# Cross attention and routed FFN on eight cores: fp32 products on row groups in place of float32r pairs, small products moved, weights loaded in pairs of chunks

## The chip, the cores and the metric

One Trainium2 chip, one program on all 8 cores; each core takes 256 of the 2048 tokens and loads its own copy of all weights. The metric is the device time of the slowest core in microseconds (us).

## The reference

`x` is (4, 512, 1024), the context (4, 64, 1024), all weights 1024 by 1024, everything fp32:

```python
x = x + tanh(g_xattn[0]) * xattn(layernorm(x), ctx)
x = x + tanh(g_ffn[0]) * ffn(layernorm(x))
# xattn(text, features):
Q = text @ Wq.T + bq;  K = features @ Wk.T + bk
attended = softmax(Q @ K.T / sqrt(1024)) @ features
# ffn(xf):                      gate_w, in and out scales are (8, 1024)
routing = softmax(xf @ gate_w.T)
out = ((xf * (routing @ in_channel_scale)) @ sign(weight).T) * (routing @ out_channel_scale) + bias
```

## The kernel before

A core holds its 256 tokens as two tiles of 128 rows (`t` is 0 or 1). 1024 columns are eight chunks of 128. Each engine has its own list of instructions, written out by hand in the order in which it is to run; semaphores (one for each kind of result) are the only link between them. The order of the list is therefore the schedule.

Stages of TensorE (PE), in its order:

1. `keep_warm` (L721): 5 products of a bf16 filler, then 8 transposes of the context (L733), then 5 more fillers.
2. The small products (L737 to L747), ahead of everything else: the gates spread over the partitions (L740); `bq` and `bk` each turned into columns by 8 products of one row and one column (L742, L744); `gate_w` turned (L746).
3. K = ctx Wk (`products`, L749, run at L809). For each chunk c of the contraction: two sides (banks 4 and 5) times two halves of 256 columns. The stationary operand has 64 columns, and the two halves of a side go to PSUM partitions 0 to 63 and 64 to 127. `k_between` puts other work ahead of a chunk: the centred context turned (L781) at c = 4, x tile 0 turned (L774) at c = 5, context times context and gates (L789) at c = 6.
4. K copied out and turned (`turn_rows`, L761), `bk` added by VectorE on the way back (`turned_k`, L539), then K Wq in the same form (L820), with `bias_of_k` (L796) at c = 3. Its weights arrive as `wq_sb`. Copied out and turned again.
5. `scores(0)` (L827), softmax, `attend(0)` (L872), routing, `in_scales(0)` (L860), `out_scales(0)` (L896), then the FFN of tile 0 with the same steps of tile 1 in its gaps, then the FFN of tile 1 (L899 to L908).

`attend`, `in_scales` and `out_scales` are products with 64 or 8 useful rows of contraction. They run in float32r with all 128 rows: an operand is split into a rounded part and the rest, and the parts stand in different rows or in a second product. The split costs an ACT copy and a DVE subtraction for each operand: `ctx_split` (L382, L522), `scale_split` (L398, L536), `att_hi` and `att_lo` (L427, L592), `routeT` (L438, L634). One `in_scales` or `out_scales` of a tile is two products of 512 columns, one `attend` four.

SP issues every large load (L305 to L319), in order: context, wk chunks 0 to 2, x tile 0, the two scale tables four times each (they wait for the zeros of GpSimd, L334), wk chunks 3 to 6, wk chunk 7 in two sides of 256 KB, the same for wq, x tile 1. The FFN weight goes into the memory of wk and so waits for `k_made` (L317). A chunk is 512 KB with a semaphore of its own. ACT issues the small loads: gates, `bq`, `bk` and, last, `gate_w` (L372). ACT also makes the signs of the FFN weight (L455 to L465), at fixed places between its other work.

Of the kernel before, what the change touches and what calls it, by code (L numbers as in the profile page):

```python
# [19 lines left out]
def gated_cross_attention_and_routed_ffn(nc, x_rows, ctx_rows, g_xattn, g_ffn, wq_rows, bq_cols, wk_cols, bk,  # L20
# [12 lines left out]
    P = 128  # L33
    T, D = x_rows.shape
# [9 lines left out]
    GRP = 32  # L44
    EPS = 1e-5
    ROOT_D = float(D) ** 0.5
    WARM, WARM_LATER = 5, 5
# [15 lines left out]
    with ctx:  # L63
# [13 lines left out]
        ctx_split = sb("ctx_split", [P, D], f32r)  # L77
# [10 lines left out]
        bT = sb("bT", [P, 2, CH])  # L88
# [3 lines left out]
        scale_raw = sb("scale_raw", [P, 2, D])  # L92
        scale_split = sb("scale_split", [P, 2, D], f32r)
# [8 lines left out]
        low_rows = sb("low_rows", [P, 1])  # L102
# [9 lines left out]
        att_raw = sb("att_raw", [NC, NT, P])  # L112
        att_hi = sb("att_hi", [P, NT, P], f32r)
        att_lo = sb("att_lo", [P, NT, P], f32r)
        route = sb("route", [P, NT, 4, GRP])
        routeT = sb("routeT", [P, NT, P], f32r)
# [21 lines left out]
        rsum4 = sb("rsum4", [P, NT])  # L138
        rrec4 = sb("rrec4", [P, NT])
# [46 lines left out]
        pool_zeros = sem("pool_zeros")  # L186
        scale_zero = sem("scale_zero")
# [3 lines left out]
        small_ready = sem("small_ready")  # L191
# [8 lines left out]
        ctx_hi = sem("ctx_hi")  # L200
        ctx_lo = sem("ctx_lo")
# [3 lines left out]
        scale_hi = sem("scale_hi")  # L205
        scale_ready = sem("scale_ready")
        low_rows_ready = sem("low_rows_ready")
# [3 lines left out]
        kT_ready = sem("kT_ready")  # L211
# [19 lines left out]
        att_raw_ready = sem("att_raw_ready")  # L231
        att_hi_ready = sem("att_hi_ready")
        att_lo_ready = sem("att_lo_ready")
# [7 lines left out]
        route_hi = sem("route_hi")  # L241
        route_lo = sem("route_lo")
# [43 lines left out]
        def _(sp):  # L286
# [31 lines left out]
            load_chunks(w_raw, w_cols, w_loaded, range(CH))  # L318
# [9 lines left out]
        def _(pool):  # L328
# [5 lines left out]
            nc.gpsimd.memset(scale_raw[:, :, :], 0.0).then_inc(scale_zero, 1)  # L334
            nc.gpsimd.memset(neg_half[:, :], -0.5)
            nc.gpsimd.memset(route[:, :, :, :], 0.0).then_inc(pool_zeros, 1)

            pool.wait_ge(pool_zeros, 1)
# [28 lines left out]
        def _(act):  # L367
# [10 lines left out]
            act.wait_ge(small_ready, 2)  # L378
            nc.scalar.activation(tgates[:, :], gates[:, :], ACT.Tanh).then_inc(tanh_ready, 1)  # L379
            nc.scalar.activation(bq_wide[:, :, :], bT[:, 0, :].unsqueeze(2).to_broadcast([P, CH, P]), ACT.Copy).then_inc(bq_wide_ready, 1)  # L380
            act.wait_ge(cc_ready, 1)
            nc.scalar.activation(ctx_split[:, :], ctx_sb[:, :], ACT.Copy).then_inc(ctx_hi, 1)  # L382
# [11 lines left out]
            def scales_high(n):  # L394

                act.wait_ge(scale_loaded[n], 16 * 4)
                act.wait_ge(low_rows_ready, 4)
                nc.scalar.activation(scale_split[:, n, :], scale_raw[:, n, :], ACT.Copy, scale=low_rows[:, 0:1]).then_inc(scale_hi, 1)  # L398
# [12 lines left out]
            act.wait_ge(cbias_made, 1)  # L411
# [12 lines left out]
            def weights_high(t):  # L424
                act.wait_ge(attT_made, t + 1)
                nc.scalar.activation(att_raw[:, t, :], small(t)[HI, TURNED:TURNED + P], ACT.Copy).then_inc(att_raw_ready, 1)
                nc.scalar.activation(att_hi[:, t, :], small(t)[:, TURNED:TURNED + P], ACT.Copy).then_inc(att_hi_ready, 1)  # L427

            def exp_route(t):

                act.wait_ge(logit_ready, t + 1)
                act.wait_ge(rstd1_ready, t + 1)
                nc.scalar.activation(route[:, t, :, 0:E], logit_less[:, t, :].unsqueeze(1).to_broadcast([P, 4, E]),
                                     ACT.Exp, scale=rstd1[:, t:t + 1], accum_out=rsum4[:, t:t + 1]).then_inc(rexp_ready, 1)

            def route_high(t):
                act.wait_ge(routeT_made, t + 1)
                nc.scalar.activation(routeT[:, t, :], small(t)[:, TURNED:TURNED + P], ACT.Copy).then_inc(route_hi, 1)  # L438
# [16 lines left out]
            def signs(pieces):  # L455

                for i in pieces:
                    c, h = i // 2, i % 2
                    act.wait_ge(w_loaded[c], 16)
                    nc.scalar.activation(signT[:, c, half(h)], w_raw[:, c, half(h)], ACT.Sign).then_inc(sign_ready, 1)  # L460

            def whole_signs(cs):
                for c in cs:
                    act.wait_ge(w_loaded[c], 16)
# [5 lines left out]
            weights_high(0)  # L470
# [4 lines left out]
            route_high(0)  # L475
# [4 lines left out]
            weights_high(1)  # L480
# [5 lines left out]
            route_high(1)  # L486
# [6 lines left out]
        def _(dve):  # L493
# [12 lines left out]
            for i in range(4):  # L506
                nc.vector.memset(low_rows[i * GRP:(i + 1) * GRP, :], float(i % 2)).then_inc(low_rows_ready, 1)
            dve.wait_ge(ctxT_made, 2)
            nc.vector.tensor_copy(ctxT[:, chunks(1), :], turned(bank[3])).then_inc(ctxT_ready[1], 1)
            dve.wait_ge(small_made, 1)  # L510
            nc.vector.tensor_copy(gates[:, :], bank[6][:, 0:2]).then_inc(small_ready, 1)  # L511
            nc.vector.tensor_copy(bT[:, :, :], bank[6][:, 8:8 + 2 * CH].rearrange("p (b c) -> p b c", c=CH)).then_inc(small_ready, 1)  # L512
            nc.vector.tensor_scalar(gatesT, bank[6][:, 64:64 + CH * E].rearrange("p (c e) -> p c e", e=E), ROOT_D, None,
                                    ALU.mult).then_inc(gwT_ready, 1)
# [6 lines left out]
            dve.wait_ge(ctx_hi, 1)  # L521
            nc.vector.tensor_tensor(ctx_split[LO, :], ctx_sb[LO, :], ctx_split[LO, :].bitcast(f32), ALU.subtract).then_inc(ctx_lo, 1)  # L522
# [10 lines left out]
            def scales_low(n):  # L533

                dve.wait_ge(scale_hi, n + 1)
                nc.vector.tensor_tensor(scale_split[:, n, :], scale_raw[:, n, :], scale_split[:, n, :].bitcast(f32),  # L536
                                        ALU.subtract).then_inc(scale_ready, 1)

            def turned_k(side):  # L539

                dve.wait_ge(k_turned, side + 1)
# [465 lines left out]
```

## Time and profile before

| | us |
|---|---|
| three runs, median (lowest, highest) | 77.95 (77.42, 78.25) |
| the profiled execution, its own time | 77.92 |
| span from its first to its last instruction, core 7, the slowest | 76.1 |
| spans of the cores 0 to 7 | 74.5, 74.5, 73.9, 75.7, 75.2, 73.6, 74.2, 76.1 |
| PE busy, core 7 | 65.2 |

The profiled execution is longer than its span by 1.8 us, which lie outside the instructions. Times in the prediction are those of core 7 from the start of its span unless a core is named. An fp32 product is two instructions in the records (so x32 is 16 products), a float32r product or a transpose is one.

### The profile page before, as it was taken

How to read it: one execution, taken by the hardware profiler on the slowest of the kernel's cores; microseconds unless marked ns; L12 is line 12 of the kernel's file. 1: busy time of each engine (PE TensorE's matmuls, PEld its weight loads, DVE VectorE, ACT ScalarE, POOL GpSimd, SP SyncE). 2: the span in 40 equal slices, each digit the busy share in tenths (PEclk: the TensorE clock that was granted, in tenths of full speed). 3: DMA queues.
4: the chain of work that ended last, by engine and by line, in shares of the span. 5: the costliest groups of instructions: out<-in, count | busy, mean ns of one | idle time of the engine just before them, and what ended most of it. 6: DMA issues, size and time to landing. Idle time of an engine off the chain costs nothing.

```text
span 76.1 us, 1198 instructions; the slowest of 8 cores (73.6 to 76.1 us)
## 1 busy us (share of the span) xinstructions
PE 65.2 (86%) x404; PEld 48.8 (64%) x404; DVE 35.7 (47%) x105; ACT 28.0 (37%) x57; POOL 9.9 (13%) x15
## 2 busy tenths in 40 slices
PE   2959189999999999389999893989999999999920
PEld 0252089998565679055966382877767788789910
DVE  4002000003949450830000669966969896897540
ACT  0525000001450796200000406977998884160000
POOL 5800000000000300000000020200002996000000
PEclk9999999999999999999999999999999999999996
DMA  0798999999999999999999999620000000025322
GB/s 0 202 235 263 295 263 237 170 261 402 386 377 325 288 288 332 295 340 335 362 323 332 340 364 340 258 121 26 0 0 0 13 0 0 0 79 197 138 69 69
DMA packets 5645, 15.84 MB, mean 208 GB/s; under 512 B 638, under 2 KB 1918, under 8 KB 5640
## 3 DMA queue, kind: packets, MB, share of 16 engines
q1 hardware_dynamic: 5616, 15.73, 65.5%
q10 hardware_dynamic: 24, 0.04, 0.3%
q8 instruction: 3, 0.05, 0.2%
q14 instruction: 2, 0.02, 0.1%
HBM read 14.72 MB, written 1.05 MB: 207 GB/s over the span
## 4 chain that ended last, share of the span: by engine, by line
PE 70%; DMA 10%; ACT 7%; DVE 6%; ACTq 2%; issue 1%
PE bank L906 20%; PE bank L756 20%; DMA gw<-in_gate_w 10%; PE bank L742 5%; PE bank L744 4%; PE bank L827 4%; PE bank L796 3%; PE bank L883 2%; ACT signT L460 2%; DVE scale_split L536 2%; ACT scale_split L398 2%; PE bank L860 1%; PE bank L774 1%; PE bank L872 1%; PE bank L896 1%
## 5 line engine op out<-in xcount | busy, mean ns | idle before, releaser
L756 PE MATMUL bank<-wk_sb,kqgT 128*64 128x256 f32 x64 | 10.5, 483 | 0.0
L906 PE MATMUL bank<-signT,aT_hi 128*128 128x512 f32 (+1 forms) x40 | 9.9, 357 | 0.0
L906 PE MATMUL bank<-signT,aT_lo 128*128 128x512 f32 (+1 forms) x40 | 9.8, 354 | 0.0
L756 PEld LDWEIGHTS bank<-wk_sb,kqgT 128*64 128x64 f32 x64 | 5.9, 175 | 3.0 <-issue 2.4
L756 PE MATMUL bank<-wq_sb,kT 128*64 128x256 f32 x64 | 7.3, 382 | 0.3 <-DVE kT L543 0.3
L906 PEld LDWEIGHTS bank<-signT,aT_hi 128*128 128x128 f32 x40 | 6.5, 188 | 1.3 <-issue 0.2
L906 PEld LDWEIGHTS bank<-signT,aT_lo 128*128 128x128 f32 x40 | 6.5, 189 | 0.9
L460 ACT ACTIVATE signT<-wk_sb 128x512 fp32r<-128x512 f32 x12 | 7.0, 623 | 0.0
L341 POOL TENSOR_TENSOR rstd<-var_x,neg_half 128x1 f32<-128x1 f32 x2 | 1.2, 600 | 41.1 <-DVE var_x L531 41.1
L756 PEld LDWEIGHTS bank<-wq_sb,kT 128*64 128x64 f32 x64 | 4.4, 137 | 2.6 <-DVE kT L543 0.5
L511 DVE COPY gates<-bank 128x2 f32<-128x2 f32 x1 | 0.2, 159 | 12.2 <-PE bank L746 12.2
L724 PE MATMUL bank<-filler 128*128 128x512 bf16 x10 | 4.6, 629 | 1.5 <-DVE filler L504 1.5
L364 POOL TENSOR_TENSOR wq_sb<-xc,bias_wide 128x1024 f32<-128x1024 f32 x2 | 4.9, 2430 | 1.2 <-DVE bias_wide L662 1.1
L742 PE MATMUL bank<-ones,bq_row 1*128 1x1 f32 x16 | 4.7, 360 | 0.0
L827 PE MATMUL bank<-kqgT,xcT 128*128 128x136 f32 x32 | 4.4, 282 | 0.2 <-DVE kqgT L564 0.2
L379 ACT ACTIVATE tgates<-gates 128x2 f32<-128x2 f32 x1 | 0.2, 204 | 11.9 <-DVE bT L512 11.9
L742 PEld LDWEIGHTS bank<-ones,bq_row 1*128 1x128 f32 x16 | 4.6, 331 | 0.0
L827 PEld LDWEIGHTS bank<-kqgT,xcT 128*128 128x128 f32 x32 | 4.1, 190 | 0.6 <-issue 0.4
L744 PE MATMUL bank<-ones,bk_row 1*128 1x1 f32 x16 | 4.5, 347 | 0.0
L562 DVE COPY rows_sb<-bank 128x256 f32<-128x256 f32 x1 | 0.4, 425 | 8.5 <-PE bank L756 8.5
L536 DVE TENSOR_TENSOR scale_split<-scale_raw,scale_split 128x1024 fp32r<-128x1024 f32 x2 | 2.5, 1226 | 3.7 <-ACT scale_split L398 3.7
L744 PEld LDWEIGHTS bank<-ones,bk_row 1*128 1x128 f32 x16 | 4.2, 318 | 0.0
(117 smaller groups left out, 101.0 us busy)
## 6 DMA issues: line engine op xcount, KB each, us to landing
wk_sb<-in_w_cols SPq DMA_DIRECT2D x8, 512.0 KB, 14.0
wk_sb<-in_wk_cols SPq DMA_DIRECT2D x7, 512.0 KB, 10.0
wq_sb<-in_wq_rows SPq DMA_DIRECT2D x7, 512.0 KB, 15.5
x_sb<-in_x_rows SPq DMA_DIRECT2D x2, 512.0 KB, 14.4
out_y<-wq_sb SPq DMA_DIRECT2D x3, 256.0 KB, 2.1
wk_sb<-in_wk_cols SPq DMA_DIRECT2D x2, 256.0 KB, 12.5
wq_sb<-in_wq_rows SPq DMA_DIRECT2D x2, 256.0 KB, 17.1
bias_wide<-in_ffn_bias SPq DMA_DIRECT2D x1, 512.0 KB, 17.2
```

The lines of the kernel that those rows point to most:

```text
L364: nc.gpsimd.tensor_tensor(x1b[:, t, :], xc[:, t, :], bias_wide[:, :], ALU.add).then_inc(x1b_ready, 1)
L398: nc.scalar.activation(scale_split[:, n, :], scale_raw[:, n, :], ACT.Copy, scale=low_rows[:, 0:1]).then_inc(scale_hi, 1)
L460: nc.scalar.activation(signT[:, c, half(h)], w_raw[:, c, half(h)], ACT.Sign).then_inc(sign_ready, 1)
L536: nc.vector.tensor_tensor(scale_split[:, n, :], scale_raw[:, n, :], scale_split[:, n, :].bitcast(f32), ALU.subtract).then_inc(scale_ready, 1)
L724: nc.tensor.matmul(bank[b][:, :], filler[:, 0:P], filler[:, :], start=True, stop=True)
L742: nc.tensor.matmul(bank[6][:, 8 + c:9 + c], bq_row[0:1, :].rearrange("a (p c) -> a c p", c=CH)[:, c, :], ones[0:1, 0:1], start=True, stop= ...
L744: nc.tensor.matmul(bank[6][:, 8 + CH + c:9 + CH + c], bk_row[0:1, c * P:(c + 1) * P], ones[0:1, 0:1], start=True, stop=True)
L756: last = nc.tensor.matmul(bank[banks[side]][half_ * NC:(half_ + 1) * NC, 0:COLS], rows_T[:, c, :], src[:, c, columns(half_, side)], start= ...
L796: last = nc.tensor.matmul(bank[4][:, 0:NC], bq_wide[:, c, :], kT[:, c, :], start=(c == 0), stop=(c == CH - 1))
L827: last = nc.tensor.matmul(small(t)[:, 0:SW], xcT[:, t, c, :], kqgT[:, c, :], start=(c == 0), stop=(c == LAST))
L883: last = nc.tensor.transpose(b[:, (c - first) * P:(c - first + 1) * P], a_rows[:, t, c * P:(c + 1) * P], ident[:, :])
L906: last = nc.tensor.matmul(b[:, 0:width], (aT_hi, aT_lo)[i][:, t, c, :], signT[:, c, first:first + width], start=(c == 0 and i == 0), stop= ...
```

## The change

- `attend`, `in_scales` and `out_scales` become plain fp32 products. The operand for columns 0 to 511 lies in partitions from 0 on, that for columns 512 to 1023 in partitions from 64 on, and each half is one product with 64 (attend) or 8 (scales) rows of contraction. All splits go, with their ACT copies, DVE subtractions, memsets and semaphores. The scale tables need 4 small loads, not 8, and no zeros ahead of them.
- The small products leave the front. Gates and `gate_w` are done at c = 5 of K; `bk` is added to K in PSUM by four products with one row (`add_bk`); `bq` is turned into columns at c = 3 of K Wq (`spread_bq`), and `bias_of_k` goes from c = 3 to c = 5.
- x tile 0 is turned after K, half before and half after the turning of K. The copy of side 1 of K goes from DVE to ACT. `context_products` goes from c = 6 to c = 7.
- `out_scales(0)` is no longer split around `turn_input(0, 0)` and `(0, 1)`, and `attend(1)` no longer around `route_turn(1)`.
- 7 and 6 fillers, not 5 and 5.
- Loads: chunks come two at a time in transfers of 1 MB with one semaphore for both (wk 1+2, 3+4, 5+6; wq 0+1, 2+3, 4+5; the FFN weight 0+1, 2+3, 4+5, 6+7); wk 0, wk 7, wq 6 and wq 7 stay single. x tile 0 comes behind wk 3+4, the scale tables behind wq 0+1 and wq 2+3.

The core of the diff (deletions of the splits, of the old block of small products and of renamed semaphores are left out):

```diff
-    WARM, WARM_LATER = 5, 5
+    WARM, WARM_LATER = 7, 6
+    RR = NC + E
...
+            def load_pairs(dst, src, loaded, firsts):
+                for c in firsts:
+                    sp.dma_start(dst[:, c:c + 2, :], src[c * P:(c + 2) * P, :].rearrange("(c p) d -> p c d", p=P)).then_inc(loaded[c + 1], 16)
...
             def load_scales(n, src):
-                for g in range(4):
-                    sp.dma_start(scale_raw[g * GRP:g * GRP + E, n, :], src).then_inc(scale_loaded[n], 16)
+                for h in range(2):
+                    sp.dma_start(scale_rows[h * NC:h * NC + E, n, :], src[:, half(h)]).then_inc(scale_loaded[n], 16)
 
             sp.dma_start(ctx_sb[HI, :], ctx_rows).then_inc(ctx_loaded, 16)
-            load_chunks(wk_sb, wk_cols, wk_loaded, range(0, 3))
+            load_chunks(wk_sb, wk_cols, wk_loaded, range(0, 1))
+            load_pairs(wk_sb, wk_cols, wk_loaded, (1, 3))
             load_x(0)
-            sp.wait_ge(scale_zero, 1)
+            load_pairs(wk_sb, wk_cols, wk_loaded, (5,))
+            load_sides(wk_sb, wk_cols, wk_loaded)
+            load_pairs(wq_sb, wq_rows, wq_loaded, (0,))
             load_scales(0, in_scale)
+            load_pairs(wq_sb, wq_rows, wq_loaded, (2,))
             load_scales(1, out_scale)
-            load_chunks(wk_sb, wk_cols, wk_loaded, range(3, LAST))
-            load_sides(wk_sb, wk_cols, wk_loaded)
-            load_chunks(wq_sb, wq_rows, wq_loaded, range(0, LAST))
+            load_pairs(wq_sb, wq_rows, wq_loaded, (4,))
+            load_chunks(wq_sb, wq_rows, wq_loaded, range(6, LAST))
             load_sides(wq_sb, wq_rows, wq_loaded)
             load_x(1)
 
             sp.wait_ge(k_made, SIDES)
-            load_chunks(w_raw, w_cols, w_loaded, range(CH))
+            load_pairs(w_raw, w_cols, w_loaded, range(0, CH, 2))
...
             centre_second(0)
+            act.wait_ge(gates_ready, 1)
+            nc.scalar.activation(tgates[:, :], gates[:, :], ACT.Tanh).then_inc(tanh_ready, 1)
             act.wait_ge(ccT_made, 1)
             nc.scalar.activation(ccT[:, :, :], bank[3][:, :].rearrange("p (c n) -> p c n", n=NC), ACT.Copy).then_inc(ccT_ready, 1)
-            scales_high(0)
-            turned_x(0, (0, 1))
             act.wait_ge(cc_made, 1)
             nc.scalar.activation(cc_sb[:, 1:], bank[2][HI, 0:GC], ACT.Copy).then_inc(cc_copied, 1)
-            scales_high(1)
 
             act.wait_ge(k_made, 2)
             nc.scalar.activation(rows_sb[:, COLS:], bank[K_BANKS[1]][:, 0:COLS], ACT.Copy).then_inc(k_rows[1], 1)
+            turned_x(0, (0,))
+            act.wait_ge(k_turned, 2)
+            nc.scalar.activation(on_side(kT, 1), turned_side(1), ACT.Copy).then_inc(kT_ready[1], 1)
+            turned_x(0, (1,))
+            act.wait_ge(bq_ready, 1)
+            nc.scalar.activation(bq_wide[:, :, :], bqT[:, :].unsqueeze(2).to_broadcast([P, CH, P]), ACT.Copy).then_inc(bq_wide_ready, 1)
...
-                nc.scalar.activation(att_raw[:, t, :], small(t)[HI, TURNED:TURNED + P], ACT.Copy).then_inc(att_raw_ready, 1)
-                nc.scalar.activation(att_hi[:, t, :], small(t)[:, TURNED:TURNED + P], ACT.Copy).then_inc(att_hi_ready, 1)
+                nc.scalar.activation(att[:, t, :], small(t)[:, TURNED:TURNED + P], ACT.Copy).then_inc(att_ready, 1)
...
-                    act.wait_ge(w_loaded[c], 16)
+                    act.wait_ge(w_loaded[c | 1], 16)
...
+            dve.wait_ge(small_made, 1)
+            nc.vector.tensor_copy(gates[:, :], bank[6][:, 0:2]).then_inc(gates_ready, 1)
+            nc.vector.tensor_scalar(gatesT, bank[6][:, 64:64 + CH * E].rearrange("p (c e) -> p c e", e=E), ROOT_D, None,
+                                    ALU.mult).then_inc(gwT_ready, 1)
             dve.wait_ge(tanh_ready, 1)
-            nc.vector.tensor_scalar(tg_root[:, :], tgates[:, 1:2], 16.0 * ROOT_D, None, ALU.mult)
-            scales_low(0)
-            scales_low(1)
+            nc.vector.tensor_scalar(tg_root[:, :], tgates[:, 1:2], 4.0 * ROOT_D, None, ALU.mult)
             dve.wait_ge(k_made, 1)
             nc.vector.tensor_copy(rows_sb[:, 0:COLS], bank[K_BANKS[0]][:, 0:COLS]).then_inc(k_rows[0], 1)
-            for side in range(SIDES):
-                turned_k(side)
+            dve.wait_ge(k_turned, 1)
+            nc.vector.tensor_copy(on_side(kT, 0), turned_side(0)).then_inc(kT_ready[0], 1)
+            dve.wait_ge(bq_made, 1)
+            nc.vector.tensor_copy(bqT[:, :], bank[K_BANKS[1]][:, 0:CH]).then_inc(bq_ready, 1)
...
-            def products(rows_T, src, loaded, banks, made, between):
+            def small_products():
+                pe.wait_ge(ones_ready, 1)
+                pe.wait_ge(small_loaded, 64)
+                pe.wait_ge(gw_loaded, 16)
+                nc.tensor.matmul(bank[6][:, 0:2], ones[0:1, :], gate_row[0:1, :], start=True, stop=True)
+                for c in range(CH):
+                    last = nc.tensor.transpose(bank[6][:, 64 + c * E:64 + (c + 1) * E], gw[:, c * P:(c + 1) * P], ident[0:E, 0:E])
+                last.then_inc(small_made, 1)
+
+            def add_bk():
+                for side in range(SIDES):
+                    for half_ in range(2):
+                        nc.tensor.matmul(bank[K_BANKS[side]][half_ * NC:(half_ + 1) * NC, 0:COLS], ones[0:1, 0:NC],
+                                         bk_row[0:1, columns(half_, side)], start=False, stop=False)
+
+            def spread_bq():
+                for c in range(CH):
+                    last = nc.tensor.matmul(bank[K_BANKS[1]][:, c:c + 1], bq_row[0:1, :].rearrange("a (p c) -> a c p", c=CH)[:, c, :],
+                                            ones[0:1, 0:1], start=True, stop=True)
+                last.then_inc(bq_made, 1)
+
+            def products(rows_T, src, loaded, paired, banks, made, between):
                 for c in range(CH):
                     between(c)
                     for side in range(SIDES):
                         if c == LAST or side == 0:
-                            pe.wait_ge(loaded[c + side], 16)
+                            pe.wait_ge(loaded[paired.get(c, c) + side], 16)
...
-                    turn_x(0, (0, 1))
-                if c == 6:
+                    small_products()
+                    add_bk()
+                if c == 7:
                     context_products()
 
-            products(ctxT, wk_sb, wk_loaded, K_BANKS, k_made, k_between)
+            products(ctxT, wk_sb, wk_loaded, {c: c + 1 for c in (1, 3, 5)}, K_BANKS, k_made, k_between)
+            turn_x(0, (0,))
             pe.wait_ge(cc_copied, 1)
+            turn_rows(0, k_rows, k_turned)
             pe.wait_ge(ccT_ready, 1)
-            turn_rows(k_rows, k_turned)
+            turn_rows(1, k_rows, k_turned)
+            turn_x(0, (1,))
 
             def kq_between(c):
                 if c in (0, PER_SIDE):
-                    pe.wait_ge(kT_ready, c // PER_SIDE + 1)
+                    pe.wait_ge(kT_ready[c // PER_SIDE], 1)
                 if c == 3:
+                    spread_bq()
+                if c == 5:
                     bias_of_k()
 
-            products(kT, wq_sb, wq_loaded, KQ_BANKS, kq_made, kq_between)
-            turn_rows(kq_rows, kq_turned)
+            products(kT, wq_sb, wq_loaded, {c: c + 1 for c in (0, 2, 4)}, KQ_BANKS, kq_made, kq_between)
+            turn_rows(0, kq_rows, kq_turned)
+            turn_rows(1, kq_rows, kq_turned)
...
+                pe.wait_ge(scale_loaded[0], 16 * 2)
+                pe.wait_ge(routeT_ready, t + 1)
                 for h in range(2):
                     pe.wait_ge(x1_ready, 2 * t + h + 1)
-                    if h == 0:
-                        pe.wait_ge(route_hi, t + 1)
-                        pe.wait_ge(route_lo, t + 1)
-                    nc.tensor.matmul(pair(t)[h][:, :], routeT[:, t, :], scale_split[:, 0, half(h)], start=True, stop=True).then_inc(is_made, 1)
+                    nc.tensor.matmul(pair(t)[h][:, :], routeT[rows_of(h, E), t, :], scale_rows[rows_of(h, E), 0, :],
+                                     start=True, stop=True).then_inc(is_made, 1)
 
             def attend(t, halves):
 
-                pe.wait_ge(ctx_lo, 1)
-                pe.wait_ge(att_hi_ready, t + 1)
-                pe.wait_ge(att_lo_ready, t + 1)
+                pe.wait_ge(cc_ready, 1)
+                pe.wait_ge(att_ready, t + 1)
                 for h in halves:
                     if t == 1:
 
                         pe.wait_ge((aT_lo_ready, osr_ready)[h], h + 1)
-                    for i, part in enumerate((att_hi[:, t, :], att_lo[:, t, :])):
-                        last = nc.tensor.matmul(pair(t)[h][:, :], part, ctx_split[:, half(h)], start=(i == 0), stop=(i == 1))
-                    last.then_inc(rows_made, 1)
+                    nc.tensor.matmul(pair(t)[h][:, :], att[rows_of(h, NC), t, :], ctx_sb[rows_of(h, NC), half(h)],
+                                     start=True, stop=True).then_inc(rows_made, 1)
...
-                    nc.tensor.matmul(out_scales_bank(t, h)[:, :], routeT[:, t, :], scale_split[:, 1, half(h)], start=True, stop=True)\
+                    nc.tensor.matmul(out_scales_bank(t, h)[:, :], routeT[rows_of(h, E), t, :], scale_rows[rows_of(h, E), 1, :], start=True, stop=True)\
                       .then_inc(os_made, 1)
...
-            out_scales(0, (0,))
+            out_scales(0, (0, 1))
             turn_input(0, 0)
             turn_input(0, 1)
-            out_scales(0, (1,))
...
-            attend(1, (0,))
             route_turn(1)
-            attend(1, (1,))
+            attend(1, (0, 1))
```

## Rows read from the trace of the kernel before

**Rows 1.** The page of the profile: its first line.
```profile
span 76.1 us, 1198 instructions; the slowest of 8 cores (73.6 to 76.1 us)
```

**Rows 2.** The chain that ended last, core 7: start us, us, what.
```profile
2.32 7.44 DMA gw<-in_gate_w
...
10.44 0.46 PE bank L742 x2
10.89 0.43 PE bank L744 x2
...
17.49 0.86 PE bank L746 x8
18.35 6.21 PE bank L756 x32
24.56 0.64 PE bank L781 x8
25.20 1.01 PE bank L756 x8
...
28.25 0.93 PE bank L789 x15
...
33.21 2.81 PE bank L756 x24
36.02 1.93 PE bank L796 x16
...
42.03 0.44 DVE rows_sb L562
```

**Rows 3.** Busy time by stretch, core 7: stretch, engines, granted clock, DMA share, GB/s.
```profile
0.00:11.00 11.00, 6.76 (x24) 3.24 (x24) 1.23 (x7) 2.72 (x3) 2.73 (x9) 1.00 0.80 210
0.00:16.60 16.60, 12.36 (x49) 8.84 (x49) 1.23 (x7) 2.72 (x3) 2.73 (x9) 1.00 0.86 209
0.00:18.20 18.20, 13.96 (x60) 10.44 (x60) 1.23 (x7) 2.72 (x3) 2.73 (x9) 1.00 0.87 225
0.00:30.90 30.90, 26.66 (x156) 18.80 (x156) 8.74 (x25) 9.41 (x13) 3.38 (x10) 1.00 0.93 271
0.00:34.00 34.00, 28.15 (x168) 19.79 (x170) 10.74 (x28) 9.79 (x14) 3.38 (x10) 1.00 0.94 275
```

**Rows 4.** Issues under way at 2.7, 8.2 and 16.9 us, core 7: us to landing last.
```profile
wk_sb<-in_wk_cols SPq DMA_DIRECT2D x1, 512.0 KB, 8.5
...
wk_sb<-in_wk_cols SPq DMA_DIRECT2D x1, 512.0 KB, 10.0
...
wq_sb<-in_wq_rows SPq DMA_DIRECT2D x1, 512.0 KB, 14.0
```

**Rows 5.** Issue under way at 20.0 us, core 4 (the same wq chunk 3).
```profile
wq_sb<-in_wq_rows SPq DMA_DIRECT2D x1, 512.0 KB, 13.7
```

**Rows 6.** The chain that ended last, core 5, 8 to 12 us.
```profile
8.58 0.47 PE bank L742 x2
9.05 0.22 PE bank L744 x2
```

**Rows 7.** The chain that ended last, core 7, from the scores on.
```profile
43.56 2.10 PE bank L827 x16
...
47.37 0.16 ACT att_raw L426
...
51.83 0.56 PE bank L860 x2
...
56.30 0.37 PE bank L846 x2
...
58.73 0.47 PE bank L872 x2
...
61.22 0.46 PE bank L860 x2
...
66.76 0.47 PE bank L896 x2
```

More of the change, by code:

```diff
@@ L111, in gated_cross_attention_and_routed_ffn @@
         e2 = sb("e2", [P, NT, 2, NC])
[L112 to L116, printed above, removed]
+        att = sb("att", [P, NT, P])
+        route = sb("route", [P, NT, 2 * NC])
+        routeT = sb("routeT", [RR, NT, P])
         xgc = sb("xgc", [P, NT, GC])
@@ L137, in gated_cross_attention_and_routed_ffn @@
         rmax = sb("rmax", [P, NT])
-        rsum4 = sb("rsum4", [P, NT])
-        rrec4 = sb("rrec4", [P, NT])
+        rsum2 = sb("rsum2", [P, NT])
+        rrec2 = sb("rrec2", [P, NT])
         rfin = sb("rfin", [P, NT])
@@ L190, in gated_cross_attention_and_routed_ffn @@
         small_made = sem("small_made")
-        small_ready = sem("small_ready")
+        gates_ready = sem("gates_ready")
+        bq_made = sem("bq_made")
+        bq_ready = sem("bq_ready")
         gwT_ready = sem("gwT_ready")
@@ L210, in gated_cross_attention_and_routed_ffn @@
         k_turned = sem("k_turned")
-        kT_ready = sem("kT_ready")
+        kT_ready = [sem(f"kT_ready{side}") for side in range(SIDES)]
         cbias_made = sem("cbias_made")
@@ L377, in _ @@
             nc.scalar.activation(ctx_sb[LO, :], ctx_sb[HI, :], ACT.Copy).then_inc(ctx_twice, 1)
[L378 to L382, printed above, removed]
             def centre_second(t):
@@ L432, in exp_route, with route_turned @@
                 act.wait_ge(rstd1_ready, t + 1)
-                nc.scalar.activation(route[:, t, :, 0:E], logit_less[:, t, :].unsqueeze(1).to_broadcast([P, 4, E]),
-                                     ACT.Exp, scale=rstd1[:, t:t + 1], accum_out=rsum4[:, t:t + 1]).then_inc(rexp_ready, 1)
-            def route_high(t):
+                act.wait_ge(pool_ready, 1)
+                twice = route[:, t, :].rearrange("p (h n) -> p h n", n=NC)[:, :, 0:E]
+                nc.scalar.activation(twice, logit_less[:, t, :].unsqueeze(1).to_broadcast([P, 2, E]),
+                                     ACT.Exp, scale=rstd1[:, t:t + 1], accum_out=rsum2[:, t:t + 1]).then_inc(rexp_ready, 1)
+            def route_turned(t):
                 act.wait_ge(routeT_made, t + 1)
-                nc.scalar.activation(routeT[:, t, :], small(t)[:, TURNED:TURNED + P], ACT.Copy).then_inc(route_hi, 1)
+                nc.scalar.activation(routeT[:, t, :], small(t)[0:RR, TURNED:TURNED + P], ACT.Copy).then_inc(routeT_ready, 1)
             def input_high(t, pieces):
@@ L531, in statistics @@
                 nc.vector.tensor_scalar(var_x[:, t:t + 1], stats_x[:, t, 1:2], EPS, float(D), ALU.add, ALU.mult).then_inc(var_ready, 1)
[L533 to L541, printed above, removed]
-                bias = on_side(bT[:, 1, :].unsqueeze(2), side).to_broadcast([P, 2, PER_SIDE, NC])
-                nc.vector.tensor_tensor(on_side(kT, side), turned_side(side), bias, ALU.add).then_inc(kT_ready, 1)
             def centre_first(t):
@@ L630, in add_attention @@
                                                in1=xc[:, t, half(h)], op0=ALU.mult, op1=ALU.add).then_inc(x1_ready, 1)
-            def route_low(t):
-                dve.wait_ge(route_hi, t + 1)
-                nc.vector.tensor_tensor(routeT[LO, t, :], small(t)[LO, TURNED:TURNED + P], routeT[LO, t, :].bitcast(f32),
-                                        ALU.subtract).then_inc(route_lo, 1)
             def scale_input(t, i):
@@ L735, in _ @@
             keep_warm(WARM_LATER, 7)
-            pe.wait_ge(ones_ready, 1)
-            pe.wait_ge(small_loaded, 64)
-            pe.wait_ge(gw_loaded, 16)
-            nc.tensor.matmul(bank[6][:, 0:2], ones[0:1, :], gate_row[0:1, :], start=True, stop=True)
-            for c in range(CH):
-                nc.tensor.matmul(bank[6][:, 8 + c:9 + c], bq_row[0:1, :].rearrange("a (p c) -> a c p", c=CH)[:, c, :], ones[0:1, 0:1],
-                                 start=True, stop=True)
-                nc.tensor.matmul(bank[6][:, 8 + CH + c:9 + CH + c], bk_row[0:1, c * P:(c + 1) * P], ones[0:1, 0:1], start=True, stop=True)
-            for c in range(CH):
-                last = nc.tensor.transpose(bank[6][:, 64 + c * E:64 + (c + 1) * E], gw[:, c * P:(c + 1) * P], ident[0:E, 0:E])
-            last.then_inc(small_made, 1)
-            def products(rows_T, src, loaded, banks, made, between):
+            def small_products():
[17 more added lines that the diff above has]
+            def products(rows_T, src, loaded, paired, banks, made, between):
                 for c in range(CH):
@@ L759, in products, with turn_rows @@
                             last.then_inc(made, 1)
-            def turn_rows(ready, made):
-                for side in range(SIDES):
-                    pe.wait_ge(ready[side], 1)
-                    for i in range(PER_SIDE):
-                        k = side * PER_SIDE + i
-                        last = nc.tensor.transpose(bank[TURN_BANKS[side]][:, i * P:(i + 1) * P], rows_sb[:, k * P:(k + 1) * P], ident[:, :])
-                    last.then_inc(made, 1)
+            def turn_rows(side, ready, made):
+                pe.wait_ge(ready[side], 1)
+                for i in range(PER_SIDE):
+                    k = side * PER_SIDE + i
+                    last = nc.tensor.transpose(bank[TURN_BANKS[side]][:, i * P:(i + 1) * P], rows_sb[:, k * P:(k + 1) * P], ident[:, :])
+                last.then_inc(made, 1)
             def turn_x(t, halves):
```

78 lines of the change are left out of this document (22 added, 56 removed).

## The prediction

> **What bounds the kernel now.** I read the page first (one span, one slowest core [rows 1]), then the chain that ended last, because the busy shares average over unlike stages. The chain in its first 18 us is not arithmetic: it waits for `gate_w`, the last small load, until 9.75 us, and then PE does 16 products of one column by one row at about 0.45 us each and 8 small transposes, to 18.35 us [rows 2]. K takes until 31 us, K Wq until 42.03 us. From the scores on the chain is nearly all PE; from 42.03 us to the end are 76.1 - 42.0 = 34.1 us.
>
> Second view: the stretches with their GB/s, since taking 8.5 us off the front helps only if the weights are there. The DMA share is 0.80 by 11 us and 0.93 by 31 us: the loads run without a gap, and K stands in their shade. Multiplied out, core 7 has moved 2.31 MB by 11.0 us, 3.47 by 16.6, 4.10 by 18.2, 8.37 by 30.9 and 9.35 by 34.0 [rows 3]. Third view: landings. wk chunk 2 (issued at about 2.4 us) lands at 10.9, chunk 3 (8.15) at 18.2, wq chunk 3 (16.9) at 30.9 [rows 4]. In order of issue these are bytes 1.84, 3.15 and 7.34 million (a chunk is 0.524 MB, context and scale tables 0.26 each, x 0.524). So a transfer lands when 0.5 to 1.0 MB more than its place in the order has been moved. That rule gives the landings of the new order.
>
> **The front and K.** Nothing now stands between the fillers and K but wk chunk 0. Of wk 3+4 the place is 0.26 + 5 x 0.524 = 2.88 MB, with a lead of 0.6 that is 3.48 MB: 16.6 us. wk 5+6 (place 4.46, behind x): 5.4 MB, 21.6 us (from the 0.39 MB per us between the two stretches around it). wk 7: 5.98 MB, 23.2 us. wq 2+3 (7.11 + 1.0 = 8.11): 30.0 us. wq 4+5 (8.19 + 1.0): 33.6 us. I keep the measured byte curve; 0.19 MB less of scale tables is in the places.
>
> PE from 16.6 us. The first 32 records of K ran in 6.21 us, 1.55 a chunk, the next in 1.01 [rows 2], and the granted clock reads 1.00 in both; ahead of the slow ones PE had been idle or on one-column products, so this is the 1.2 GHz level against 2.4. In the new kernel PE waits for transfers between chunks 0, 2 and 4, so I charge chunks 3 and 4 the slow price: 1.55 + 0.64 (context turned, L781) + 1.55, gates (one product, as L742) 0.5 and `gate_w` 0.86, `add_bk`, four products of the form of one chunk, 1.0 to 1.55, take 1.25: 23.0 us. Chunks 5 and 6 are there (21.6): 2 x 1.01. `context_products` 0.93, chunk 7 1.01: 27.0 us. Half of x turned 0.5 (the 8 transposes at L774 take about one chunk's time), two transposes of K 0.22, the copy of kT 0.45 (L562, of the same size, took 0.44): K Wq starts at 28.2, not 33.2 us. Cover: the copies of x by ACT lie beside this and are due only for the scores.
>
> **K Wq.** Chunks 0 and 1 end at 30.1, chunk 2 (landed at 30.0) at 31.0. Then `spread_bq`. This is the term that I find against the change: one bq product costs 0.46 us here [rows 2], and on core 5, where the bk product beside it ran at 0.22 instead of 0.43, the bq product still cost 0.47 [rows 6]. It doesn't get cheaper with the clock, so eight are 3.7 us, and they have been moved from the front, where they stood beside the loads, to a place where PE may no longer be waiting for anything. 34.7 us. Chunks 3 and 4 (landed at 33.6) 1.9: 36.6; `bias_of_k` 1.93: 38.5; its operand `bq_wide`, made by DVE and ACT after 34.7, has the 1.9 us of two chunks for it, which is four times the 0.44 of a copy of a quarter its size, so it is in time. Chunks 5 to 7, 2.8 (24 records took 2.81): 41.3 us, and side 0, which starts the copy, at 40.9. Before: 42.03. So K starts some ten us earlier, K Wq five, and **1.1 us are gained** at its end. Bounds: if K runs at the fast price and `add_bk` at 1.0, K Wq starts at 26.8, but chunk 2 still waits until 30.0: 40.8. If the loads come 1.3 us earlier too, 39.6 (gain 2.4). If PE falls to the slow level in the bq products, as it did in the same products before [rows 2, 6], chunks 3 and 4 and `bias_of_k` lengthen by some 2 us: 42.9.
>
> **Which core.** The metric is the slowest core, and the change makes the start of each depend on its loads instead of `gate_w`. Core 4's wq chunk 3, issued at 19.9 us, lands at 33.6 [rows 5], 2.7 us after core 7's. That cost nothing before. With it, chunk 2 ends at 33.6 and side 0 at 43.5, 1.5 us later than before. One core of eight was so late; the tables it may be due to get smaller. I take a quarter of the 2.6 us between the two ends, +0.6.
>
> **Row groups.** Where the trace has no product on row groups, I bound it. An fp32 product on 64 stationary columns, two beside each other in column groups, took 2.81 us for 12 products of 256 columns, 0.47 a pair, so a pair of 512 columns is 0.90 to 0.94 if row groups overlap as column groups do, and 1.9 if they don't; eight fp32 products over all rows of 136 columns took 2.10 [rows 2, 7], which is the same 1.9 ns a column. I take the pair as overlapping, since its halves write different banks. Entering costs something: `sums`, 64 rows and 73 columns, costs 0.37 us between products of 128 rows [rows 7] where its columns are worth 0.13; I take 0.1 of it and 0.24 as the upper end. So a pair is 1.0 (0.9 to 1.15; 1.9 without overlap). It replaces: `in_scales` 0.56 and 0.46, `out_scales` 0.47 twice, `attend` 0.94 twice (L872 x2 is one half) [rows 7]. Added: 0.44 + 0.54 + 2 x 0.53 + 2 x 0.06 = 2.2 us, all on the chain, since PE has no gap there. Against it: one ACT copy in the weights (`att_raw`, 0.16 on the chain [rows 7]) and subtractions on DVE that others hide already (the in_scales wait ends with the scores on PE, not with `routeT`). **Net +2.0 us** (1.3 to 2.5; +7 without overlap).
>
> A rule that speaks against the change stands in the Trainium skill (TensorEngine Tiling (Array Packing), Key Properties): to change the tiling mode the array drains, while tiles in one mode run in parallel. The 0.37 us of `sums` agree with a drain of a tenth or two. By the rule without my trace the six pairs would each carry a drain going in and one coming out, nearer to my upper end.
>
> **Loads of the FFN weight.** A sign of chunk 0 now waits for chunk 1 too. Before, the first sign ran 4 us after wk's place was refilled, so the pairing costs 0; if the loads came 4 us later than K asks, it would be late first and hold x tile 1 behind it on ACT. SP issues half as many transfers; with a DMA share near 1.0 its issue is not the limit, so 0 there too.
>
> **Sum.** 76.1 - 1.1 + 0.6 + 2.0 = 77.6 for the span, and 1.8 outside it: 79.4 us, against 77.92 of the profiled execution, which is the median (77.95) within 0.1. I say 79.3.
>
> **Rivals.** (1) The other side: the loads come earlier and the clock holds. The stretch from 11 to 16.6 us moved only 1.16 MB, 0.21 per us, against 0.34 later; if that dip came from the eight scale transfers, it goes. Place: wq 2+3 lands at 28.7, side 0 ends at 39.6 (-2.4), row pairs +1.3: 77.92 - 1.1 = 76.8 us. It decides from the point where side 0 of K Wq ends before 39.3 (40.0 with the pairs at +1.3). For it: the dip. Against it: the share was 1.0 in the dip, so no transfer was missing, and eight cores must all be early. Chance 0.22. (2) Transfers of 1 MB move faster as such. By what the chain shows, PE is bound by `spread_bq` once wq 2+3 is there, so loads earlier by a tenth (3 us at 30) leave K Wq to start at 26.8 and run through in 8.8 + 3.7 us: side 0 at 39.3, -2.7, +2.0: 77.2. For it: nothing in rows 3, all whose transfers are of one size. Chance 0.08. This is a rule of the Trainium skill (DMA: Bandwidth & Descriptors, Bandwidth): batch to 1 MiB or more for at least three quarters of the peak. (3) The row groups don't overlap: +7 in place of +2.0, 84.4 us. Against it: the column groups do. Chance 0.07. (4) The clock falls in `spread_bq` on the slowest core: +2.0, 81.3 us. For it: the bk products were at 0.22 us on core 5 and are at 0.43 on core 7, both after quiet stretches [rows 2, 6]. Against it: here chunks of full products stand before and behind. Chance 0.13. My forecast has 0.50.
>
> **Numbers.** Range 76.7 to 81.9: from the first rival to the fourth, with the late core. A measurement here can tell about 1%. Faster by over 1% (below 77.2): 0.24, from rivals 1 and half of 2. Within 1%: 0.18. Slower: 0.58.
>
> **What would show it.** After: K Wq's chunk 2 ends near 31 us and PE is then on the bq products for 3.7 us; its side 0 copy at 41; waits for wk and wq loads, none for `gate_w`; pairs of row-group products starting within some ns of each other and costing 1.0 on the chain; DVE and ACT busy less by some 5 us each with nothing gained from it. Wrong if `spread_bq` costs less than 2 us, if the pairs cost 0.5, or if the end of K Wq is before 39.

## The result, and the profile after

The changed kernel takes 85.22 us (median of 4 runs, 84.58 to 86.51), the kernel before 77.69 (4 runs, 77.17 to 78.25). The ratio is 1.094, with an interval from 1.082 to 1.106. I forecast 79.3, range 76.7 to 81.9: the direction is right, the size is not, and the time lies 3.3 us above the range. Either kernel has executions in which the cores of a die are slowed by some per cent; ratios with an interval leave these out, and where too few others are left, the fastest run is given. The profile is of the slowest of the four runs (86.51 us), so what follows leans on what all cores share.

First the page of the changed kernel: its first line, PE's, and the clock in 40 slices (tenths of full speed).

```profile
span 84.7 us, 1166 instructions; the slowest of 8 cores (78.8 to 84.7 us)
...
PE 75.2 (89%) x407; PEld 49.9 (59%) x407; DVE 31.2 (37%) x93; ACT 25.1 (30%) x53; POOL 8.1 (10%) x14
...
PEclk9999997555555999995559999997599999999999
```

PE is busy 10 us longer than before, with about as many instructions (407 for 404). The clock row has three dips: in K, in K Wq, and where the FFN begins. Three stretches of core 7 (the column behind POOL is the granted clock):

```profile
14.00:28.00 14.00, 14.00 (x81) 8.90 (x81) 2.55 (x9) 1.64 (x4) 0.65 (x1) 0.52 0.99 329
28.00:45.00 17.00, 17.00 (x103) 12.97 (x100) 1.02 (x3) 3.13 (x6) 0.00 (x0) 0.80 1.01 340
45.00:60.00 15.00, 13.30 (x80) 8.53 (x75) 9.88 (x37) 8.03 (x22) 1.10 (x2) 0.94 0.16 45
```

The last two of them before the change:

```profile
28.00:45.00 17.00, 15.08 (x136) 10.95 (x133) 5.36 (x12) 3.03 (x7) 0.00 (x0) 1.00 1.01 336
45.00:60.00 15.00, 13.48 (x76) 10.59 (x75) 11.78 (x50) 12.21 (x33) 2.49 (x4) 1.00 0.29 110
```

A 0.50 is the level of 1.2 GHz, 1.00 that of 2.4. Then the chain that ended last, the lines that answer to [rows 2] and [rows 7]:

```profile
2.45 11.32 DMA wk_sb<-in_wk_cols
...
13.82 1.98 PE bank L722 x8
...
22.01 3.61 PE bank L722 x16
25.62 1.79 PE bank L754 x15
27.42 1.03 PE bank L722 x8
...
29.91 2.74 PE bank L722 x24
32.65 3.89 PE bank L711 x16
36.54 2.41 PE bank L722 x16
38.94 3.61 PE bank L761 x16
42.55 3.35 PE bank L722 x20
...
45.92 0.44 DVE rows_sb L533
...
47.45 2.11 PE bank L799 x16
...
52.56 1.06 PE bank L844 x4
...
55.55 1.06 PE bank L833 x4
56.61 0.43 PE bank L799 x2
57.04 1.06 PE bank L868 x4
58.09 0.90 PE bank L855 x4
...
59.09 2.05 PE bank L878 x4
```

Read from the top. The front is gone: `gate_w` is no longer in the chain, and chunks 3 and 4 of K start at 13.8 us. But K then costs 1.8 to 2.0 us a chunk up to 25.6, more than the 1.55 that I had read as the slow price [rows 2], and K Wq starts at 29.9, only 3.3 us before its old start. Its three first chunks run at 0.91 each, without a wait. The bq products take 3.89 us, and behind them `bias_of_k` takes 3.61 where it took 1.93. Side 0 of K Wq is copied at 45.9, not 42.0. From there to the end are 38.8 us, not 34.1. So core 7 lost 3.9 us before the copy and 4.7 behind it, 8.6 in all.

The other cores are alike in form. The copy of K Wq is in the chain at 42.6, 40.6, 40.0, 43.8, 41.6, 46.3 (there the copy of side 1), 41.0 and 45.9 us on cores 0 to 7 (40.5, 40.4, 39.8, 41.7, 41.3, 39.7, 40.1, 42.0 before). In the stretch from 28 to 45 us the clock's mean is under 1.00 on all eight, as it is from 45 to 60 us; before, both were 1.00 on all eight. In the later stretch the fall starts behind the two pairs of 8 rows on seven cores; on core 5 it is only the end of the fall in K Wq, and its clock is 1.00 from 46.5 us on.

### The profile page after: what moved, and what is told of

It reads as the page before. It is cut to its first block, busy times and chain, and to the rows that moved or that the text cites. A ratio compares the mean times of both kernels' runs of the same rounds, so it can differ in the third digit from the quotient of the medians.

```text
span 84.7 us, 1166 instructions; the slowest of 8 cores (78.8 to 84.7 us)
## 1 busy us (share of the span) xinstructions
PE 75.2 (89%) x407; PEld 49.9 (59%) x407; DVE 31.2 (37%) x93; ACT 25.1 (30%) x53; POOL 8.1 (10%) x14
## 4 chain that ended last, share of the span: by engine, by line
PE 77%; DMA 13%; DVE 3%; SPq 2%; issue 1%; ACT 1%
PE bank L722 20%; PE bank L878 20%; DMA wk_sb<-in_wk_cols 13%; PE bank L799 5%; PE bank L711 5%; PE bank L761 4%; PE bank L855 3%; PE bank L844 3%; PE bank L868 2%; PE bank L833 2%; PE bank L739 2%; PE bank L706 2%; PE bank L754 2%; PE bank L746 1%; PE bank L731 1%
## 5 line engine op out<-in xcount | busy, mean ns | idle before, releaser
L722 PE MATMUL bank<-wk_sb,kqgT 128*64 128x256 f32 x64 | 12.0, 520 | 3.1 <-DMA wk_sb<-in_wk_cols 3.1
L878 PE MATMUL bank<-signT,aT_hi 128*128 128x512 f32 (+1 forms) x40 | 10.9, 386 | 0.1
L722 PE MATMUL bank<-wq_sb,kT 128*64 128x256 f32 x64 | 9.1, 440 | 0.0
L681 PE MATMUL bank<-filler 128*128 128x512 bf16 x13 | 5.3, 578 | 1.5 <-DVE filler L492 1.5
L485 DVE BATCH_NORM_STATS2 st<-x_sb 128x6 f32<-128x512 f32 x4 | 2.6, 682 | 7.1 <-DMA x_sb<-in_x_rows 7.1
L375 ACT ACTIVATE xc<-x_sb,nmean_x 128x512 f32<-128x512 f32 x2 | 1.4, 714 | 11.3 <-DVE nmean_x L509 11.3
L432 ACT ACTIVATE aT_hi<-bank 128x512 fp32r<-128x512 f32 (+1 forms) x5 | 2.6, 512 | 5.0 <-PE bank L855 4.9
L711 PE MATMUL bank<-ones,bq_row 1*128 1x1 f32 x16 | 4.0, 373 | 0.0
L761 PEld LDWEIGHTS bank<-kT,bq_wide 128*128 128x128 f32 x16 | 3.5, 330 | 0.8 <-issue 0.8
L681 PEld LDWEIGHTS bank<-filler 128*128 128x128 bf16 x13 | 1.6, 135 | 3.9 <-issue 2.2
```

Source lines behind the costliest of these rows:

```text
L432: nc.scalar.activation(aT_hi[:, t, cs, :], src, ACT.Copy).then_inc(aT_hi_ready, 1)
L485: steps.done(nc.vector.bn_stats(st[:, h, :], src[:, half(h)]))
L681: nc.tensor.matmul(bank[b][:, :], filler[:, 0:P], filler[:, :], start=True, stop=True)
L711: last = nc.tensor.matmul(bank[K_BANKS[1]][:, c:c + 1], bq_row[0:1, :].rearrange("a (p c) -> a c p", c=CH)[:, c, :], ones[0:1, 0:1], start ...
L722: last = nc.tensor.matmul(bank[banks[side]][half_ * NC:(half_ + 1) * NC, 0:COLS], rows_T[:, c, :], src[:, c, columns(half_, side)], start= ...
L761: last = nc.tensor.matmul(bank[4][:, 0:NC], bq_wide[:, c, :], kT[:, c, :], start=(c == 0), stop=(c == CH - 1))
```

## The experiments

Theory A: the row-group pairs and the bq products cost what the chain shows, and the rest is PE's clock, which falls behind the bq products and behind the pairs of 8 rows. Rivals: the pairing of the chunks costs (B), the fall has another origin (C), what is freed turns into a wait for wq (D).

**Single chunks.** The changed kernel and this one were first timed in different calls, so both ran again in one.

```diff
-            load_pairs(wk_sb, wk_cols, wk_loaded, (1, 3))
+            load_chunks(wk_sb, wk_cols, wk_loaded, range(1, 5))
```
(and so on for all pairs)

> The changed kernel with every chunk loaded singly (512 KB, a semaphore each) in the same order. Theory A (the loss is in the row-group products and in falls of PE's granted clock, the pairing is free): 85.2 us, within 1 us. Rival B (the pairing is what costs: PE idles 2 us for wk 3+4 and the clock falls there for all of K): the first fall of the granted clock goes and the time is 82 to 83 us.

84.22 us against 78.03, ratio 1.070 (1.061 to 1.078): at the edge of what A allows (85.2, within 1), and above the 82 to 83 of B.

> The changed kernel once more, as the reference for the run with single chunks on the same chip: 1.09 times the kernel before.

> The changed kernel with single chunks, on the same chip. If the pairing costs, its ratio to before stays at 1.07 while the paired one is at 1.09; if it is free, as the equal starts of K Wq in both (25.0 to 29.8 and 25.6 to 28.2 us) let expect, the two are within 1% of each other.

85.88 us paired and 85.34 single (ratio 1.092, 1.085 to 1.099), before 78.25: 0.6% apart, less than the runs of one kernel scatter (single 82.9 to 88.4). The fall in K, which B wanted gone, is there on all eight cores with single chunks (0.76 to 0.88 from 14 to 28 us in the first of these runs). So no cost of the pairing is to be seen, and B, which asked for 2 us or more, falls. What remains unexplained is that the single-chunk kernel is at 1.070 in one call and at 1.092 in another.

**The row groups alone**, on the kernel before: splits gone, three products as row groups in the order that the change gives them, small products in front, loads single.

> The kernel before with the row-group products alone (splits gone, small products still in front, single loads). Theory A: from the scores on as in the changed kernel, +4.7 us (pairs at 1.06 each, 0.15 to 0.2 at each exit, a fall of the clock after the two pairs of 8 rows), less about 1 us for the splits of the scale tables that stood before K's copy: 81.4 us. Rival C (the fall of the clock has another origin and the pairs cost only their own 2.2 us): 78.9 us, with the granted clock at 1.00 from 50 to 60 us.

81.64 us, before 78.03: as theory A has it (81.4). The fall behind the scales is on all eight cores; on each it starts behind the second pair of 8 rows or at its end. Core 7 from 45 to 60 us, then the chain where the FFN starts:

```profile
45.00:60.00 15.00, 14.70 (x67) 9.27 (x66) 8.33 (x34) 10.31 (x28) 1.73 (x3) 0.89 0.21 57
```
```profile
51.37 0.59 PE bank L842 x4
51.96 0.30 issue
52.26 1.98 PE bank L865 x4
54.24 0.85 PE bank L842 x4
```

**64 rows instead of 8**, in both kernels. The added rows of both operands are zeros, for which the loads of the scale tables wait once more.

```diff
-routeT[rows_of(h, E), t, :], scale_rows[rows_of(h, E), 0, :]
+routeT[rows_of(h, NC), t, :], scale_rows[rows_of(h, NC), 0, :]
```

> The changed kernel with in_scales and out_scales over 64 rows of contraction instead of 8, the added rows being zeros. If the fall of the clock behind these products comes from how few rows of the array they use, it goes: the stretch from K Wq's copy to the end is 37.0 us instead of 38.8, and the time 83.4 us. If it comes from the form as such (two groups beside each other, fp32) or from zeros doing no work, it stays: 85.2 us.

> The row-group products alone on the kernel before, with in_scales and out_scales over 64 rows of contraction (the added ones zeros) instead of 8. If the 8 rows make the clock fall, no core falls after 45 us, the stretch from K Wq's copy to the end is 37.0 us on each, and the time is 1.5 to 1.8 us under the 81.6 of the run with 8 rows (1.046 times before): 80 us, 1.025. If not, 1.046.

On the row groups alone the fall is gone on six of eight cores; the same rows of core 7:

```profile
45.00:60.00 15.00, 14.65 (x74) 9.20 (x75) 9.60 (x40) 11.91 (x31) 2.39 (x3) 1.00 0.34 96
```
```profile
52.32 0.59 PE bank L844 x4
52.91 0.30 issue
53.21 1.16 PE bank L867 x4
54.37 0.44 PE bank L844 x4
```

The same four records of the FFN cost 1.16, not 1.98, and the next transposes 0.44, not 0.85. On the other two cores (0 and 4) the clock falls at 47.0 and 45.0 us, which is 4 to 5 us before the first of the scale products; core 0 of the run with 8 rows has such a fall (46.0 us) besides the one behind the scales. So a fall behind the scales is on eight of eight cores with 8 rows and on none with 64. From the copy to the end are 37.5 us on those six (40.15 to 77.6 on core 7), 39.1 on the other two, 33.9 to 34.1 before. So the pairs cost 3.4 us of themselves and one fall 1.2 to 1.9. I expected 37.0.

In the changed kernel, too, no core falls behind the scales with 64 rows: the clock is 1.00 from 47 us on, on all eight. But the totals did not follow: 85.67 us where 83.4 was expected, and 80.79 and 81.08 in the two fastest runs (before 78.25, about 1.03) where 80 was. In the former the fall in K Wq was longer instead (copies at 40.1 to 46.8 us), and core 5 above, with as late a copy, had no fall behind the scales with 8 rows either; in the latter the slowest core was one of the two with the earlier fall.

That rows matter is shown by the stretch, not by the total, and in one execution of each. Eight rows don't bring the fall every time: in the run with bq loaded as a column, further down, four cores of eight run on at 1.00 behind the same products of 8 rows. One of them, core 4:

```profile
45.00:60.00 15.00, 14.70 (x69) 8.87 (x68) 9.85 (x34) 10.17 (x23) 5.33 (x3) 1.00 0.23 55
```

These four also have 37.4 to 37.6 us from the copy to the end, which bears out the 3.4 us of the pairs without a fall. Since the added rows are zeros, the sums are the same; that the rows addressed count and not what stands in them fits this, but no run fills them otherwise.

**The bq products earlier**, ahead of chunk 3 of K.

> The changed kernel with the eight bq products ahead of chunk 3 of K, where PE waits for its load. Theory A: K Wq loses 3.9 us of products and the fall of the clock behind them (some 2.4 us on core 7, all of it on every core): 79 to 80 us. Rival D (K Wq then waits for wq 2+3 and later loads instead, so most comes back as a wait): 83 us.

83.51 us, before 78.03. The 79 to 80 of theory A missed, and D named the right number for a wrong reason. Core 7, 14 to 28 and 28 to 45 us:

```profile
14.00:28.00 14.00, 14.00 (x71) 8.90 (x72) 2.62 (x10) 1.41 (x3) 0.65 (x1) 0.55 1.00 329
28.00:45.00 17.00, 15.80 (x135) 11.71 (x133) 4.12 (x14) 4.29 (x10) 0.55 (x1) 0.97 1.01 338
```

K Wq now runs at full clock for most of its length but K doesn't: PE is busy all the time from 14 to 28 us, at 0.55. Core 7 was that slow there before this edit too (0.52); the other cores show the move. From 14 to 28 us six of the eight are now at 0.55 to 0.63, where seven were at 0.83 to 0.96, and from 28 to 45 us seven are at 0.94 to 1.00 (core 3 at 0.80), where the highest was 0.90. The fall moved with the products. K Wq starts at 31.8 us on core 7, 1.9 later than in the changed kernel.

**bq loaded as a column**, the eight products gone.

```diff
-            act.dma_start(bq_row[:, :], bq_cols.rearrange("(a p) c -> a (p c)", a=1)).then_inc(small_loaded, 16)
+            act.dma_start(bqT[:, :], bq_cols).then_inc(bq_ready, 16)
```

> The changed kernel with bq loaded straight into its column form by its own small load; the eight one-column products are gone altogether. Theory A: K Wq gets back 3.9 us of products and the fall of the granted clock that followed them (1.5 to 4 us): 79.5 to 80 us, one fall in K and one behind the scales left. Rival D (the loads of wq take the place of the products): 82.5 us.

The fastest run is 80.13 us against a fastest of 77.43 before, where 79.5 to 80 was expected; there is no interval for it. Core 7, 28 to 45 us, and the chain:

```profile
28.00:45.00 17.00, 14.80 (x112) 10.47 (x111) 6.79 (x27) 5.34 (x16) 1.10 (x2) 1.00 1.01 337
```
```profile
16.57 14.03 DMA wq_sb<-in_wq_rows
30.59 0.04 issue
30.63 1.08 PE bank L712 x8
31.72 1.93 PE bank L751 x16
33.65 2.33 PE bank L712 x20
35.98 0.02 issue
36.00 0.44 DVE rows_sb L529
```

The clock is 1.00 in that stretch on all eight cores, `bias_of_k` is back at 1.93, and the copy comes at 35.5 to 38.6 us. Now core 7, too, waits for the weights of K Wq (until 30.6 us); in the changed kernel only cores 3 and 5 did, for 1.2 us each. So the eight tiny products cost the changed kernel 3.9 us of their own and the second fall: it is on eight cores of eight with them and on none without. (In the first profile with single chunks one core of eight, core 4, kept 1.00 from 28 to 45 us behind them.)

**float32r back, the rest of the change kept** (with the splits and the old order of the three products).

> The changed kernel with float32r splits and products over 128 rows in place of the row groups. Theory A: the stretch from the scores to the end falls back to 32.6 us from 37.3, the time to 80.5 us, and no fall of the clock behind the scales. Rival C: 83 us, with a fall of the clock at the same place.

82.52 us, ratio 1.062 (1.053 to 1.072). The stretch behind the copy is 34.0 us on core 0 (43.92 to 77.9), as before the change, and 33.9 to 34.2 on six cores; on cores 2 and 7 it is 35.7 and 35.5, with a fall that starts at 45 and 47 us, ahead of the scales. The total missed by 2 us, in part since I had put the splits of the scale tables between `cbias` and the copy of K Wq, where ACT and DVE held the copy back by 3.7 us on core 0 (40.2 to 43.9). With those splits earlier, the tables loaded behind wk 5+6, and bq loaded as a column:

> The same with float32r splits in place of the row groups, the scale tables loaded behind wk 5+6. Theory A: 4.7 us less than the run with bq loaded directly: 75 to 76 us, faster than the kernel before by 2 to 3 us, with one fall of the clock left, in K. Rival (the splits' copies or the later loads bind once K Wq is earlier): 78 us.

76.56 us, ratio 0.979 (0.975 to 0.984): 2% below the kernel before, at the edge of what counts as a difference here, and well below the changed one. Its fastest runs (75.84, 75.87) are within the 75 to 76 that was expected, but only 1.6 us below the fastest before (77.43), not 2 to 3. Its profile (78.84 us) shows one more way to lose the clock: on cores 3 and 7, the slowest, K Wq waits for wq until 34.4 us on core 3, and from 28 to 45 us the clock is 0.80 on both, with no bq products there. Why was not tested.

**Around that version.** 4 fillers ahead of chunk 1 of K and 8 ahead of chunk 3:

> The run before with 4 filler products ahead of chunk 1 of K and 8 ahead of chunk 3, where PE waits for loads. If the fall of the clock in K comes from PE being idle there, it goes, and the time falls by 1.5 to 3 us where K decides, to 73.5 us; if K Wq waits for wq anyway, the time stays at 75 to 76 us.

Ratio 0.970 (0.961 to 0.979), fastest run 74.96 us. Two cores no longer fell in K, the others still did, and the copy is at 37.3 to 39.2 us, bound by wq. Then its chunks single; then `bias_of_k` ahead of chunk 4; then, of that, the fillers out again:

```diff
-                if c == 5:
+                if c == 4:
                     bias_of_k()
```

> The run with fillers, its chunks loaded singly (512 KB, a semaphore each). If pairing delays work that waits for a load (a pair's first chunk is held until its second lands, some 1.5 us later), K and K Wq end earlier by up to 1 us and the ratio to before is 0.955 to 0.965, against 0.970. If pairs are free or move faster, 0.97 or above.

> The same with bias_of_k (1.93 us) ahead of chunk 4 of K Wq instead of chunk 5, where PE would wait for the load. K Wq is bound by its loads now: another 0.5 to 1.9 us, ratio 0.94 to 0.955. If the last loads bind, nothing.

> The same without the 12 fillers in K. If the clock in K is kept by them and K decides, 1 to 2 us slower than with them, with the granted clock at 0.50 for a part of K on most cores; if K Wq waits for its loads anyway, the same time in spite of the falls.

Single chunks: fastest run 75.32 us (fastest before 77.47), no interval. `bias_of_k` earlier: median 76.18, fastest 74.61, no interval. Without fillers: 75.68, ratio 0.970 (0.955 to 0.985), fastest 74.52. Single chunks come out near the 0.97 that was expected if pairs are free, not at 0.955 to 0.965; the earlier `bias_of_k` (about 0.96 by the fastest runs) is not at the expected 0.94 to 0.955. With so few runs these steps are inconclusive. Without the fillers the clock falls in K on all eight cores and the fastest runs are alike (74.52 and 74.61), as expected if K Wq waits for wq in any case: on these kernels the fillers bring nothing that the runs can tell.

## Why the prediction was right or wrong

Two terms of the sum failed. The end of K Wq, forecast 1.1 us earlier, came 3.9 later: I had PE back at the fast level from chunk 5 of K on and all through K Wq, and the runs show it at 1.2 GHz over most of K and behind the bq products. The row groups, forecast at +2.0, measured +4.7: 3.4 of themselves and 1.3 of the clock, which I had put at nothing.

- **The clock in K**: wrong. I charged the slow level for chunks 3 and 4 alone. On core 7 it held from 14 to 27 us, behind some 2 us in which PE had no work; this cost more than the loads gave, which came 2.8 us earlier than my byte curve had them (13.8 for 16.6). The price was low too: a chunk took 1.8 to 2.0 us, not 1.55. My 1.55 was a mean over both levels: on core 0 of the kernel before, whose first 32 records took 5.80 us, the granted clock is 0.50 up to 21 us and 1.00 from 22 on. On the whole K Wq started at 29.9 on core 7, not 28.2. Why the clock falls in K stays open: fillers in the waits removed the fall on two cores of eight.
- **`spread_bq`**: its size was right (3.9 for 3.7 us), its effect on the clock was rival 4, which I gave 0.13 and priced at 2.0 us. It happened on all eight cores. On core 7 the work behind it took 9.4 us where I had 6.2. My argument against it, that full products stand before and behind, is refuted: those behind are the ones that pay.
- **The slowest core by its loads**: the term of +0.6 had no place. Two cores waited 1.2 us for wq 2+3, but the slowest was another; the clock spread the cores.
- **The row-group pairs**: 1.06 us a pair for 1.0 forecast; row groups do overlap. In place of my 2.0 us net the runs show 3.4 without a fall (core 7 of the run with 64 rows against the kernel before). Of these 2.4 are the five pairs behind the first `attend`. That first one was not in the old chain, which ran over ACT there [rows 7]; the whole stretch from the copy to `in_scales(0)` takes 9.6 us for 9.8. The rest is around the pairs, and I had left it out: behind `in_scales` two records of scores cost 0.43, not 0.23; six records of the FFN 1.60 twice, not 1.44 and 1.40; the last forty 5.85, not 5.64; going in, `route_turn` 0.21, not 0.11; and 0.3 us of waiting ahead of the FFN. The drain that the Trainium skill names (TensorEngine Tiling (Array Packing), Key Properties) agrees with the 0.2 us at each exit, and I had charged it on the way in only.
- **The clock behind the pairs**: not foreseen, +1.3 us on core 7. I had weighed the few rows by their time alone.
- **Rivals 1 and 2** (K Wq earlier by loads): the dip in the byte curve did go (311 GB/s from 11 to 16.6 us on core 7, where it had been 0.21 MB per us, which is 210 GB/s), and it brought nothing while PE was at the slow level.
- **The pairing, 0**: no run shows a cost of it.
- **Slips**: between 18.2 and 30.9 us my own curve gives 0.34 MB per us, not 0.39, so wk 5+6 would be due at 22.1, not 21.6; and rival 1 with half of rival 2 makes 0.26, not 0.24. Neither decided anything.

Sum for core 7 against the forecast: K Wq starts 1.7 us late, the bq products take 0.2 more, and the work behind them 3.2 more, 5.0 us together at the copy (45.9 for 40.9); 2.7 us behind it (4.7 for 2.0).

## What to carry to other kernels

A price per product at one clock is half of the estimate: ask of each stretch how much of the array its products address, since here a few microseconds of products with one column, and often of those with 8 rows, doubled the price of full products behind them. Work that is cheap in the shade of a wait is best removed (here one small load for eight products), not moved. And judge an arithmetic change by the stretch behind a fixed mark (here the copy of K Wq), since the total of eight cores with falling clocks can hide 2 us either way.

## What the runs showed of the hardware that was not expected

- Four records of a 64-row or 8-row pair, 512 columns each, cost 1.06 us on the chain, the same for 8 rows as for 64.
- On the kernel with the row groups alone, the granted clock fell to 0.50 behind the pairs of 8 rows on 8 of 8 cores, and with 64 rows (56 of them zeros) on none. With bq loaded as a column 8 rows brought the fall on 4 of 8.
- A product of one column by one row with a strided stationary operand took 0.49 us at a granted clock of 1.00 (3.89 for eight), and the clock fell some 1.2 us after the last of them on core 7 (0.50 from 38 us), when full products were already running.
- In the kernel before, the records of core 7 give 1.00 over K's slow first 32 records (6.21 us against 1.01 for the next 8) [rows 2, 3], while core 0, nearly as slow there (5.80), has 0.50 up to 21 us; in the changed kernel pace and record agree (0.52 from 14 to 28 us). A granted clock of 1.00 is best checked against a product's pace.
